# A graph layer: out sums taken ahead of in sums, gate products split over both edge passes, mix and x rows joined in DRAM

## The diff under test

- **Out sums ahead.** `slot_plan` gives each of the 123 entries of the second pass one in sum and, until none is left, four out sums to three entries (123 out sums in the first 92 entries). `CROW` has 4 buffers for 3.
- **Gate parts ahead of the tail.** In the last 31 entries TensorE makes 40 products of the out sums with their weights, for the two input-gate blocks together with the product of `h`. For the two new-gate blocks the product of `h` is made in the first pass (20 products of two matmuls). They are kept in SBUF (`YSUM`). The tail makes only the product of the in sums, and VectorE adds it to `YSUM`; ScalarE takes tanh of 640 columns at a time.
- **Mix joined to x.** The mix is made in node-major rows in the first pass, added to rows of x read again, and stored to DRAM; the tail loads these rows in place of x, and GpSimd no longer adds the mix.
- **Expert gate logits** are a TensorE product of the transposed rows (20 instructions a group) in place of 20 VectorE reductions a group.
- **SyncE's transfers** for dense jobs have entries of their own: the store of the normalized rows is split in five, the reads of x, the weights and the stores of the mixed rows stand at given entries, and the last weights come after all entries of the first pass. The dense jobs number 178 for 164.

The core of the diff:

```diff
...
+GATE_ORDER = (2, 0, 3, 1)
+PART_BANKS = 6
+FIRST_AT, X_AT, MIDDLE_AT = 3, (83, 84, 85, 86, 87), 88
+MIXED_AT, STORE_AT = (98, 102, 106, 110, 114), (91, 94, 97, 100, 103)
+RANK_PER_ENTRY, LISTS_AT, DENSE_FROM, DENSE_TO, DENSE_JOBS = 2, (2, 5, 8, 11), 14, 119, 178
...
+def slot_plan():
+
+
+    slots, done, made = [], 0, 0
+    for s in range(ENT):
+        upto = min(ENT, (4 * s + 6) // 3)
+        products = 0
+        if upto == ENT and done == ENT:
+            left = ENT - s
+            products = -(-(8 * NG - made) // left)
+        slots.append((range(done, upto), range(made, made + products)))
+        done, made = upto, made + products
+    assert done == ENT and made == 8 * NG
+    return slots
...
+        YSUM = [AOUT[:, 0], AOUT[:, 1], OG[:, 0], OG[:, 1]]
...
-        CROW = [cut(RING, 4096 + s * GST_N, QC, GW) for s in range(3)]
+        CROW = [cut(RING, 4096 + s * GST_N, QC, GW) for s in range(4)]
...
+            def mixed_store(c):
+                sp.wait_ge(s_proj, c + 1)
+                sp.dma_start(xm_dram[c * GN:(c + 1) * GN, :].rearrange("(b p) c -> p b c", p=P),
+                             XMIX[:, c * GB:(c + 1) * GB, :]).then_inc(s_xms[c], 16)
...
+                if i in STORE_AT:
+                    rows_store(STORE_AT.index(i))
+                if i in X_AT:
+                    c = X_AT.index(i)
+                    if c == 0:
+                        sp.wait_ge(s_ctx, KC)
+                        sp.dma_start(KMAX[:, :], bproj.partition_broadcast(P)).then_inc(s_xm, 16)
+                    load_x(XMIX, c)
...
+                    sp.dma_start(Wh, W_h2h.rearrange("(k p) n -> p k n", p=P)).then_inc(s_w2, 16)
+                if i in MIXED_AT:
+                    mixed_store(MIXED_AT.index(i))
...
+                if i >= 4:
+                    sp.wait_ge(s_cm, i - 3)
+                sp.dma_start(CROW[i % 4].rearrange("p j w -> p (j w)"), rows[:, ds(g * GST_N, GST_N)]).then_inc(s_crow[i % 4], 16)
...
+                sp.dma_start(XL, xm_dram[g * GN:(g + 1) * GN, :].rearrange("(b p) c -> p b c", p=P)).then_inc(s_xr, 16)
...
-            gp.wait_ge(s_proj, NG)
             for g in range(NG):
                 seg = slice(g * GN, (g + 1) * GN)
                 if g:
                     gp.wait_ge(s_v1, g)
                     gp.tensor_tensor(t_rstd, t_var, half_col[:, 0:GB], ALU.pow).then_inc(s_r1, 1)
-                gp.wait_ge(s_gates, g + 1)
                 for k in range(KC):
+                    gp.wait_ge(s_gates, 4 * g + 2 * k + 1)
                     gp.tensor_tensor(XH[:, k, seg], XH[:, k, seg], GNN[:, k, :], ALU.subtract).then_inc(s_dh, 1)
-                for k in range(KC):
-                    gp.wait_ge(s_mix, g * KC + k + 1)
-                    last = gp.tensor_tensor(GNN[:, k, :], GNN[:, k, :], OG[:, k, seg], ALU.add)
-                last.then_inc(s_gnn, 1)
...
+                for c in outs:
+                    act.wait_ge(s_crow[c % 4], 16 * (c // 4 + 1))
+                    if c >= 4:
+                        act.wait_ge(s_ohc, c - 3)
+                    act.activation(KEYC[:, c % 4, :], CROW[c % 4][:, :, C], ACT.Identity,
+                                   bias=entry_off[1][:, c:c + 1]).then_inc(s_key, 1)
+                for n in range(max(parts.start - PART_BANKS, 0), parts.stop - PART_BANKS):
+                    gate_part(n)
...
+            def gates(g, sums):
+                for q in range(4):
+                    m = GATE_ORDER[q]
+                    for b, n in sums[2 * q:2 * q + 2]:
+                        act.wait_ge(s_free[b], n)
+                    y = YSUM[m][:, g * GN:(g + 1) * GN]
                     if m < 2:
-                        act.activation(IG[:, m, seg], ps[:, 0:HN], ACT.Tanh, bias=bx_h[:, m:m + 1], scale=0.5).then_inc(free[b], 1)
+                        act.activation(IG[:, m, :], y, ACT.Tanh, bias=bx_h[:, m:m + 1], scale=0.5).then_inc(s_gates, 1)
                     else:
-                        act.activation(GNN[:, m - 2, seg], ps[:, 0:HN], ACT.Tanh, bias=bx[:, m:m + 1]).then_inc(free[b], 1)
-                act.wait_ge(free[b], full[b].value())
-                act.sem_inc(s_gates, 1)
+                        act.activation(GNN[:, m - 2, :], y, ACT.Tanh, bias=bx[:, m:m + 1]).then_inc(s_gates, 1)
...
-                if g < NG - 1:
-                    gates(g + 1)
+                sums = noted(8 if g < NG - 1 else 0)
                 columns(XT1)
+                pass_by(1)
+                if sums:
+                    gates(g + 1, sums)
...
+                pe.wait_ge(s_w2, 16 * 5)
                 for g in range(NG):
                     lo = g * GN
-                    o_done = []
+                    taken(o_done[g])
+                    for q in range(3):
+                        b, ps = job()
+                        for j in range(2 * q, min(2 * q + 2, GB)):
+                            for k in range(KC):
+                                last = mm(ps[:, (j % 2) * C:(j % 2 + 1) * C], OG[:, k, lo + j * P:lo + (j + 1) * P], Wp[:, k, :],
+                                          start=k == 0, stop=k == KC - 1)
+                        last.then_inc(full[b], 1)
+                        yield
+
+                    pe.wait_ge(s_h, g + 1)
                     for q in range(4):
-                        m, h = divmod(q, 2)
+                        m, h = divmod(q + 4, 2)
                         n = slice(lo + h * HN, lo + (h + 1) * HN)
-                        o_done.append(product(HN, [(MQ[:, k, m * P:(m + 1) * P], XH[:, k, n]) for k in range(KC)]))
-                        yield
-                    taken(o_done)
-                    for h in range(2):
-                        n = slice(lo + h * HN, lo + (h + 1) * HN)
-                        for m in range(KC):
-                            product(HN, [(Wp[:, k, m * P:(m + 1) * P], OG[:, k, n]) for k in range(KC)])
-                            yield
-                pe.wait_ge(s_w2, 16 * 4)
+                        product(HN, [(Wh[:, k, m * P:(m + 1) * P], XH[:, k, n]) for k in range(KC)])
+                        yield
...
-            for i in range(ENT):
+            def gate_part(n):
+
+                g, q = divmod(n, 8)
+                m, h = divmod((q + 4) % 8, 2)
+                seg = slice(g * GN + h * HN, g * GN + (h + 1) * HN)
+                pairs = [(WC[1][:, k, m * P:(m + 1) * P], AOUT[:, k, seg]) for k in range(KC)]
+                if m < 2:
+                    pairs += [(Wh[:, k, m * P:(m + 1) * P], XH[:, k, seg]) for k in range(KC)]
+                product(HN, pairs)
+
+            for i, (outs, parts) in enumerate(slot_plan()):
...
+                for c in outs:
+                    if c >= 2:
+                        pe.wait_ge(s_ca, c - 1)
+                    pe.wait_ge(s_ohc, c + 1)
+                    for k in range(KC):
+                        for j in range(QC):
+                            last = mm(bank[2 + c % 2][:, k * P:(k + 1) * P], CROW[c % 4][:, j, k * P:(k + 1) * P], OHC[c % 2][:, j, :],
+                                      start=j == 0, stop=j == QC - 1)
+                    last.then_inc(s_cm, 1)
+                if 0 in parts:
+                    pe.wait_ge(s_ca, ENT)
+                    pe.wait_ge(s_wc, 1)
+                    jobs[0], state["low"], state["n"] = 0, 8 - PART_BANKS, PART_BANKS
+                for n in parts:
+                    gate_part(n)
...
                 for q in range(8):
-                    m, h = divmod(q, 2)
+                    m, h = GATE_ORDER[q // 2], q % 2
                     seg = slice(g * GN + h * HN, g * GN + (h + 1) * HN)
-                    pairs = []
-                    for w, t in ((Wh, XH), (WC[1], AOUT), (WC[0], AIN)):
-                        pairs += [(w[:, k, m * P:(m + 1) * P], t[:, k, seg]) for k in range(KC)]
-                    product(HN, pairs)
+                    product(HN, [(WC[0][:, k, m * P:(m + 1) * P], AIN[:, k, seg]) for k in range(KC)])
...
+                b, ps = job()
+                for j in range(GB):
+                    for k in range(KC):
+                        last = mm(ps[:, j * NEXP:(j + 1) * NEXP], XT1[:, k, j * P:(j + 1) * P], Wgate[:, k, :],
+                                  start=k == 0, stop=k == KC - 1)
+                last.then_inc(full[b], 1)
...
+                dve.wait_ge(s_xm, 16)
+                for g in range(NG):
+                    rows = XMIX[:, g * GB:(g + 1) * GB, :]
+                    dve.wait_ge(s_x[g], 32 if g < NG - 1 else 64)
+                    link(v.tensor_tensor(rows, rows, KMAX[:, :].unsqueeze(1).to_broadcast([P, GB, C]), ALU.add))
+                    for q in range(3):
+                        b, ps = next_bank()
+                        n = min(2, GB - 2 * q)
+                        v.tensor_tensor(rows[:, 2 * q:2 * q + n, :], rows[:, 2 * q:2 * q + n, :],
+                                        ps[:, 0:n * C].rearrange("p (b c) -> p b c", b=n), ALU.add).then_inc(free[b], 1)
```

(129 more changed lines are left out.)

121 lines of the change are left out of this document (55 added, 66 removed).

## What the kernel has to compute

```python
xn = layernorm(x)
# graph part, h is xn scaled by batch statistics
a_in  = segment_sum((h @ W_in  + b_in )[src] * iw[:, None], dst)
a_out = segment_sum((h @ W_out + b_out)[dst] * ow[:, None], src)
xi = concat(a_in, a_out) @ W_x2i + b_x2i        # 4 blocks of 128 columns
hh = h @ W_h2h
input_gate = sigmoid(xi[:, :256] + hh[:, :256])
new_gate   = tanh   (xi[:, 256:] + hh[:, 256:])
gnn = new_gate + input_gate * (h - new_gate)
# linear attention with a gate
mix = (out * gate) @ Wproj + bproj
x = x + gnn + mix
# shared MLP and 4 experts, top 2 by softmax(layernorm(x) @ gW + gb)
x = x + shared(layernorm(x)) + gated_experts(layernorm(x))
```

## The kernel as it stood

| | before |
|---|---|
| time, median of 3 (lowest to highest) | 1477.8 us (1476.82 to 1483.04) |
| profiled execution: its time, its span | 1485.28 us, 1483.4 us |
| granted TensorE clock, mean | 0.934 of full speed |
| TensorE busy | 1226.0 us (83%) |
| GpSimd busy | 864.0 us (58%) |
| VectorE busy | 672.4 us (45%) |
| ScalarE busy | 566.1 us (38%) |
| moved by DMA | 253.80 MB, 171 GB/s |

### Its profile

One profiled execution on the slowest core, in us unless ns is written; L12 is line 12 of the kernel. 1 busy time (PEld: TensorE's weight loads), 2 busy tenths in 40 slices (PEclk: granted clock), 3 DMA queues, 4 the chain that ended last, 5 costly groups with the idle time before them and its releaser, 6 DMA issues.

```text
span 1483.4 us, 28012 instructions
## 1 busy us (share of the span) xinstructions
PE 1226.0 (83%) x7117; PEld 1007.1 (68%) x7117; DVE 672.4 (45%) x1594; ACT 566.1 (38%) x1490; POOL 864.0 (58%) x880
## 2 busy tenths in 40 slices
PE   2566887998789997477878988999999889999978
PEld 1344665775576665377877988999999666666655
DVE  5974332333353334133443444545555155563564
ACT  6222333333333333233444454556555113313222
POOL 4687777777756766777777777777775011101110
PEclk9986898999889999799999899999999989999989
DMA  6475667777857776556667666777777000010100
GB/s 183 137 214 176 214 226 231 220 235 220 272 184 250 226 226 215 185 188 207 217 197 221 200 220 216 228 242 227 225 246 233 1 18 29 7 36 1 34 18 16
DMA packets 113795, 253.80 MB, mean 171 GB/s; under 512 B 22242, under 2 KB 40168, under 8 KB 113640
## 3 DMA queue, kind: packets, MB, share of 16 engines
q1 hardware_dynamic: 74696, 147.68, 32.9%
q0 software_dynamic: 37632, 103.01, 20.5%
q10 hardware_dynamic: 1312, 1.31, 0.3%
HBM read 193.47 MB, written 58.46 MB: 170 GB/s over the span
## 4 chain that ended last, share of the span: by engine, by line
PE 37%; POOL 23%; issue 17%; DMA 11%; DVE 4%; ACT 3%; POOLq 3%; ACTq 2%; SPq 1%; DVEq 0%
POOL XROW L643 14%; PE bank L934 12%; PE low_banks L1127 9%; POOL rows_by_source L631 8%; PE low_banks L934 7%; DMA XROW<-xn_rows,source_rows 7%; POOLq L617 2%; DMA rows_by_source<-rings,places_by_source 2%; ACT rings L840 2%; PE bank L1029 2%; DMA rings<-edges_by_target 1%; ACTq L384 1%; PE low_banks L1147 1%; PE low_banks L1155 1%; DVE AGG_in L1293 1%
## 5 line engine op out<-in xcount | busy, mean ns | idle before, releaser
L631 POOL DMA_INDIRECT rows_by_source<-rings,places_by_source x392 | 400.7, 1022 | 161.0 <-issue 115.5
L643 POOL DMA_INDIRECT XROW<-xn_rows,source_rows x392 | 399.6, 1019 | 130.8 <-issue 105.3
L1127 PE MATMUL low_banks<-XROW,rings 128*128 x984 | 282.4, 437 | 85.8 <-ACT rings L817 41.3
L1147 PE MATMUL low_banks<-rings 128*128 128x128 f32 x1968 | 258.2, 288 | 80.9 <-ACT rings L840 80.6
L840 ACT ACTIVATE rings<-XROW,small 128x256 f32 x492 | 209.7, 496 | 269.2 <-POOLq L647 226.5
L1147 PEld LDWEIGHTS low_banks<-rings 128*128 128x128 f32 x1968 | 243.2, 202 | 88.6 <-issue 88.2
L1127 PEld LDWEIGHTS low_banks<-XROW,rings 128*128 128x128 f32 x984 | 201.3, 215 | 118.9 <-issue 90.6
L815 ACT ACTIVATE rings<-low_banks x123 | 125.6, 1021 | 353.0 <-PE low_banks L1127 252.4
L1155 PE MATMUL low_banks<-rings 128*128 128x128 f32 x1968 | 246.7, 280 | 0.0
L1155 PEld LDWEIGHTS low_banks<-rings 128*128 128x128 f32 x1968 | 237.5, 197 | 0.0
L1391 DVE SCALAR_TENSOR_TENSOR rings<-rings,target_no 128x512 f32<-128x512 f32 x123 | 91.9, 749 | 169.3 <-PE low_banks L1127 150.0
(11 more groups left out here) (315 smaller groups left out, 1360.6 us busy)
## 6 DMA issues: line engine op xcount, KB each, us to landing
rings<-rows_by_source SPq DMA_DIRECT2D x123, 514.0 KB
rings<-edges_by_target SPq DMA_DIRECT2D x123, 512.0 KB, 5.1
rows_by_source<-rings,places_by_source POOLq DMA_INDIRECT x392
XROW<-xn_rows,source_rows POOLq DMA_INDIRECT x392
xn_rows<-XROW SPq DMA_DIRECT2D x1, 3200.0 KB, 15.3
x_again<-in_x SPq DMA_DIRECT2D x5, 512.0 KB
out<-rings SPq DMA_DIRECT2D x5, 512.0 KB
XROW<-in_x ACTq DMA_DIRECT2D x2, 640.0 KB, 5.8
```

Of the source, the lines that this page charges most:

```text
L631: gp.indirect_dma_start(row_dram[:, :], On(ap=ADDR[:, k:k + 1], axis=0), GST[q % 4][:, j, :], None).then_inc(s_sc[q % 4], 16)
L643: gp.indirect_dma_start(GATH[q % 4][:, j, :], None, xn_dram[:, :], On(ap=SRCI[:, k:k + 1], axis=0)).then_inc(s_ga[q % 4], 16)
L1127: last = mm(low[:, ds((slot + (j * C + 1)).with_bounds(min_val=j * C + 1, max_val=1025 + j * C), C - 1)], OHT[i % 2][:, j * P:(j + 1) * P] ...
L1147: last = mm(bank[i % 2][:, k * P:(k + 1) * P], GW_ROWS[i % 2][:, j, k * P:(k + 1) * P], OHW[i % 2][:, j, :], start=j == 0, stop=j == QC - 1)
```

## A guess before measuring

The prediction took TensorE to bound the tail and summed 1477.8 - 70 (tail) + 20 (second pass) + 6 (first pass) to about 1434 us, between 1414 and 1458.

## Measured

The edit saved 3.7% of the run time.

The changed kernel takes 1425.64 us (median of 4 runs, 1421.03 to 1427.5), against 1480.21 us for the kernel before in the same comparison: a ratio of 0.9628 with a 95% interval of 0.9591 to 0.9664, 55 us less. The profiled spans are 1425.7 and 1483.4 us.

A forecast was written before the change was run, and what follows sets the result against it.

The forecast's parts named there:

- The tail, forecast 70 us shorter: In the tail: gate products taken off TensorE, less costs of logits and exposed statistics, make it 70 us shorter.
- 17.4 us of products off each of five groups: In the tail: two gate matmuls of six remain, 8.7 us a group, saving 87 us in all.
- up to 13 us back for the logits: In the tail: 20 logit instructions a group on TensorE, at most 0.13 us each, cost up to 13 us.
- a chain of statistics laid bare: In the tail: VectorE's statistics, hidden behind 26 us of gate products, now meet only 8.7, costing a few us.
- The second pass, forecast 20 us longer: In the second pass: 120 added matmuls, partly absorbed by early TensorE idle time, make it end 20 us later.
- 65 us of products added: In the second pass: 120 matmuls of 0.54 us each add 65 us of TensorE work.
- some 45 of them absorbed: In the second pass: out sums moved ahead fill early TensorE idle time, absorbing some 45 of 65 us.
- The first pass, forecast 6 us longer: In the first pass: 21.5 us of products and more VectorE adds, less SyncE blocking, net 6 us later.
- its late part to be nearly bound by TensorE: In the first pass: TensorE is busy 44.96 of 50 us while GpSimd issues only 34 scatters.

## Review

### Why the prediction was right, and which steps of it missed

**The main cause.** The tail was bound by TensorE, and two thirds of its gate products left it. With the products of the tail padded back to their old number of matmuls and all else changed, the kernel took 1503.7 us instead of 1425.6: 78 us, more than the whole gain of 55, and 23 us above the 1480.2 us of the kernel before. So all else in the change, with the products made ahead of the tail, costs time: by the spans 12 us in the second pass and 9 us in the tail (338.1 us against 329.5), with the first pass 2 us shorter.

**The tail, forecast 70 us shorter: 70.4 measured (329.5 us to 259.1).** The total was right and its parts were not. I had 17.4 us of products off each of five groups, up to 13 us back for the logits and a few for a chain of statistics laid bare. The start of the tail gave 23.9 us: 17.5 of products, and a shorter wait behind them (4.1 us where it was 9.8), in whose chain GpSimd's additions of the mix no longer stand. With the products padded back this wait was 3.8 us, so it is no part of the products that left; that the joined mix is what shortened it was not shown by a run. I had no term for it. The four groups gave 50.5 us. The last stretch grew by 4.0; with the logits left out it was 51.7 us, 0.8 above the old.

**The logits and the statistics: the term that was mis-sized.** I put up to 13 us against the logits in all, and a few us against a wait for VectorE's statistics. That wait did not appear: TensorE goes from the gate products of the next group (1234.67 us) into the transposes of this one (1236.82 us) without a gap. From the timeline after:

```profile
1234.67 2.32 PE L1002 MATMUL low_banks<-AGG_in,dense 128*128 128x320 f32 x8
...
1236.82 1.04 PE L1011 MATMUL low_banks<-ident,rings 128*128 128x128 f32 x8
...
1239.08 3.19 PE L1282 MATMUL bank<-small,rings 128*128 128x4 f32 x20 [1.00 <-ACT rings L924]
...
1242.13 4.08 PE L1002 MATMUL bank<-rings,dense 128*128 128x320 f32 x7
```

What appeared was a lower clock. The 20 small matmuls take 3.19 us, and seven matmuls behind them 4.08 us, where eight take 2.32 at full clock; the granted clock there is 0.50, the lower of TensorE's two levels (1.2 GHz). Where the same code kept its clock, the small matmuls took 2.4 us and the group 44.6: the old 59.8 us less 17.2 of products and plus 2.2 for the logits is 44.8 us. So a group of 47.9 us has 3.3 us of lower clock in it. With the logits left out groups took 42.35 us at a clock of 1.00, the profiled tail was 236.2 us and not 259.1, and the kernel took 1401.7 us, 26 us less by the ratios to the kernel before. So the term was about 23 us in the profiled execution, where I had up to 13. With it the tail adds up: 87 us of products and 6 us at the start, less 23 us for the logits, is the measured 70. With the logits on VectorE, as before the change, the clock stayed up as well, but ScalarE waited 8.75 us for them and the kernel took 1418.4 us, little different from 1425.6.

That the small matmuls bring the clock down is supported and not settled. Leaving out each first group, which starts behind a longer wait, it fell with them in place in 8 of 15 groups of five executions, and without them in none of 9 groups of three (the kernel before, the logits on VectorE, the logits left out).

The Trainium skill, "TensorE: Matmul & The Clock Gate", section "HAM oscillation — how this bites in real kernels", describes a loop in which TensorE falls back to its lower clock at every turn because of a wait in it (HAM is the monitor that sets this clock). The trace after agrees in the fall at every turn, but the same 1.00 us wait without the small matmuls left the clock at 1.00. The section "Part 1: The HAM clock gate (the "warmup" mystery)" of that page says that the monitor runs freely and does not start with the kernel, so the place of a change varies. That would fit one thing seen here: the same tail code had the lower clock in all groups of two executions and in one or none, behind the first, of two others. No run here sets the alignment, so what decides it stays open.

**The second pass, forecast 20 us longer: 12.6 measured.** I had 65 us of products added and some 45 of them absorbed by TensorE's waits. The direction was right, and the waits took in less than I said. The pass as a whole, before and after (length, busy us of PE, PEld, DVE, ACT and POOL with counts, granted clock, DMA share, GB/s):

```profile
608.80:1153.90 545.10, 471.85 (x3936) 464.36 (x3936) 251.28 (x490) 269.34 (x859) 399.55 (x392) 0.95 0.68 216
```

```profile
608.90:1166.60 557.70, 516.52 (x4177) 493.41 (x4178) 265.56 (x511) 276.45 (x875) 395.73 (x392) 0.98 0.67 211
```

TensorE waited 73.3 us of the pass before and 41.2 after, so the waits absorbed 32 us and not 45. But its busy time grew by only 44.7 us for 65 us of products: the sums themselves took 20 us less. That term I had left out. Between 632 and 1020 us, where only sums stand, before and after:

```profile
632.00:1020.00 388.00, 330.08 (x2704) 323.61 (x2703) 173.21 (x338) 185.68 (x594) 292.87 (x288) 0.95 0.67 214
```

```profile
632.00:1020.00 388.00, 358.50 (x3130) 354.45 (x3129) 203.98 (x391) 191.23 (x616) 288.20 (x284) 0.99 0.79 249
```

TensorE is busy 28.4 us more, and does 426 instructions more in it. A matmul of the same shape took 122 ns of busy time before (330.08 / 2704) and 115 after (358.50 / 3130): 3130 x 7.5 ns is about 24 us. Most of this goes with the granted clock, up from 0.95 to 0.99: 0.04 of 388 us is 15.5 us, an estimate. It is tempting to say that filling the waits raised the clock, but that is not shown. With one out sum in each entry, as before the change, TensorE waited as long as before in this window (57.1 us against 57.9), and still the clock was 0.98 and a matmul took 118 ns; with the waits filled it was 0.97 to 1.00 in six executions. So half of the gain came without filled waits, and its cause stays open.

With the same 40 products made in one block behind the last entry, the kernel took 1466.4 us, 41 us more, so mixing them in hides about 40 of their 65 us. They need complete out sums, so they can be mixed in only because the extra out sums per entry come first; that order by itself is worth about 5 us (with the products still in one block and the order of before put back, the tail started that much later, counted from the first gather).

**The first pass, forecast 6 us longer: 0.1 measured.** With the same first pass, five executions of kernels changed elsewhere reached the first gather at 603.1 to 607.7 us where the changed kernel took 608.9 and the one before 608.8, so the pass did not grow and may be some us shorter. I took its late part to be nearly bound by TensorE, and that was right: the 21.5 us of new products made a second time moved the first gather by 17.6 us. What I mis-sized was the room ahead of it. Before, the chain of waits ran through SyncE and a transfer of edges to be scattered:

```profile
389.29 5.84 SPq L484
...
396.53 13.52 DMA rings<-edges_by_target
...
441.88 6.62 DMA rings<-edges_by_target
```

The windows from 400 to 450 us, before and after:

```profile
400.00:450.00 50.00, 33.92 (x191) 28.19 (x192) 22.89 (x40) 15.75 (x24) 28.39 (x26) 0.86 0.68 218
```

```profile
400.00:450.00 50.00, 47.55 (x261) 38.18 (x261) 18.94 (x38) 11.20 (x20) 33.57 (x34) 0.99 0.82 277
```

TensorE is busy 13.6 us more there, and GpSimd issues 34 scatters instead of 26. Those transfers of 13.52 and 6.62 us are gone from the chain after the change. This is read from the traces; that it was the placement of SyncE's large transfers was not isolated in a run.

**Together.** The forecast was -70 + 20 + 6 = -44 us; the spans give -70.4 + 12.6 + 0.1 = -57.7, so the two passes came out 13 us better. By the medians the change gave 54.6 us and the kernel beat the forecast by 8: the profiled execution of the kernel before took 1485.3 us, 5 us above its median. That the tail's total came out within 1 us is luck: the logits cost 10 us more than I had, and the wait for statistics that never appeared and 6 us at its start that I had not counted made up for that.

### What to carry to other kernels

When a stage is bound by one engine, look for a stage ahead of it in which that engine waits for another one's fixed pace, and compute there what the late stage needs and is already known; the earlier stage's bill is the work less the part of its waits that it fills, here 32 of 73 us. Price a new piece of small matmuls by what stands behind it as well: here 2.2 us of them brought 3.3 us of lower clock in each group of some executions. A total that comes out right can hide parts that do not, so take both traces apart by stage before trusting the reason.

### What the runs showed of the hardware

- The granted clock of TensorE fell to 0.50 with no wait longer than 1.0 to 1.2 us ahead of it, in a stretch of ten transposes, that wait and 20 matmuls of four columns. With the 20 matmuls left out and the wait kept it stayed at 1.00 in every group but the first. It fell in all of the tail's groups in two executions of this tail code, and in two others it stayed at 1.00 in two or three groups of four (44.6 us instead of 47.9).
- In a stretch of the second pass with only 128x128 matmuls the granted clock was 0.95 with 57.9 us of waits in 388 us and 0.99 with 29.5, and the busy time of a matmul instruction 122 and 115 ns. In a third execution it was 0.98 and 118 ns with 57.1 us of waits, so the waits alone do not set it.
- GpSimd's gathers are not quite at a pace of their own: from first to last they took 533.2 us with the gate products mixed in (530.9 to 533.9 in four other executions), 523.1 and 521.7 with the products behind them, and 529.1 in the kernel before.
